# Eight-core attention and MLP layer: w_q's last half scaled ahead of the heads, the first values' products between the row maxima, and a job's low part in front of the step's maximum

## The edit

In the first block VectorE no longer takes the low part of w_kv_up's key half (GpSimd does, behind the normalised rows), and half of the patch for pad and separator rows goes from VectorE to ScalarE, with the weight scales in front of the other half. The values' matrix and w_q's last half are loaded before the residual copies, and both norms are taken in that block. In the main block w_q's last half is rounded right after the first key jobs and no longer at the end of slot 0; slot -1's jobs (values' products) alternate with head 1's maxima; ten instead of eight jobs use four banks; VectorE's low part of a finished job comes in front of the step's maximum. Marks of w_fc start one head earlier, u is split over two heads, and the chain of small operations in `scales` works on four columns at once.

```diff
-            ROUNDS = (slice(KVD, VALUES), slice(VALUES, Q_LAST), slice(Q_LAST, WO))
+            ROUNDS = (slice(KVD, VALUES), slice(VALUES, WO))
...
-                nth = n - Q_FIRST + 1
+                nth = n - KEYS + 1
...
+                    sp.dma_start(wv_f, w_kvu[:, VALUE_COLS].rearrange("p (k c) -> p k c", c=C)).then_inc(w_in[VALUES], 16)
+                    sp.dma_start(wq_f[:, :, NH * HD // 2:NH * HD], q_cols[:, 1]).then_inc(w_in[Q_LAST], 16)
                     sp.wait_ge(rows_patched, KT // 2)
 
                     for half in range(2):
                         for odd in range(2):
                             sp.dma_start(resid[BLK * half + odd:BLK * (half + 1):2, :, :],
                                          emb[BLK * half + BLK // 2:BLK * (half + 1), :, odd, :]).then_inc(resid_in, 16)
-                    sp.dma_start(wv_f, w_kvu[:, VALUE_COLS].rearrange("p (k c) -> p k c", c=C)).then_inc(w_in[VALUES], 16)
-                    sp.dma_start(wq_f[:, :, NH * HD // 2:NH * HD], q_cols[:, 1]).then_inc(w_in[Q_LAST], 16)
...
                     pool.wait_ge(xn_ready2, NG)
+                    weight_rest(pool, KEYS)
                     weight_rest(pool, Q_FIRST)
...
+                    dve.tensor_scalar(is_sep, back_odd, -1.0, None, ALU.is_equal).then_inc(kinds_ready, 1)
                     dve.wait_ge(consts_set, MEMSETS)
-                    for m in range(KT // 2):
-                        ins = dve.tensor_scalar(patch[:, m, :], pad_sep[:, 0, :], is_pad[:, m:m + 1], None, ALU.mult)
-                    then(ins)
-                    for m in range(KT // 2):
-                        ins = dve.scalar_tensor_tensor(patch[:, m, :], pad_sep[:, 1, :], is_sep[:, m:m + 1],
-                                                       patch[:, m, :], ALU.mult, ALU.add)
-                    then(ins)
+
+                    def separators():
+                        dve.wait_ge(pads_placed, KT // 2)
+                        for m in range(KT // 2):
+                            ins = dve.scalar_tensor_tensor(patch[:, m, :], pad_sep[:, 1, :], is_sep[:, m:m + 1],
+                                                           patch[:, m, :], ALU.mult, ALU.add)
+                        then(ins)
...
                             ins = dve.bn_stats(stats[:, 2 * m + 1, :], emb[:, m, 1, :])
-                            if m == 0:
-                                weight_low(dve, KEYS)
...
                     weight_scales(dve, then, 0)
+                    separators()
                     weight_low(dve, KVD)
                     statistics(0)
...
+                    act.wait_ge(kinds_ready, 1)
+                    act.wait_ge(pad_sep_in, 16)
+                    for m in range(KT // 2):
+                        act.activation(patch[:, m, :], pad_sep[:, 0, :], ACT.Copy,
+                                       scale=odd_kind[:, 1, m:m + 1]).then_inc(pads_placed, 1)
...
                     normalise(0)
-                    x_high(0)
                     root(1)
                     normalise(1)
+                    x_high(0)
                     x_high(1)
                     fast_weights()
-                    square_sum(act, squares, VALUES)
+                    for m in (VALUES, Q_LAST):
+                        square_sum(act, squares, m)
...
-            LEAD_JOBS = 8
+            LEAD_JOBS = 10
 
             def job_bank(n):
                 return 4 + n % 4 if n < LEAD_JOBS else 6 + n % 2
 
             def job_before(n):
 
-                return n - 4 if n < LEAD_JOBS else n - 2
+                return n - 4 if n < LEAD_JOBS + 2 else n - 2
...
-            FC_MARKED_AT = range(6, 6 + KH)
+            FC_MARKED_AT = range(5, 5 + KH)
             U_SUM_AT = 6
             WO_TOP_AT = (7, 9)
             WO_SPLIT_AT = (14, 15)
-            U_SPLIT_AT = 13
+            U_SPLIT_AT = (13, 14)
+            PR_DIAG_AT = 6
...
-                    pool.memset(u_parts[:, :, :, :], 0.0).then_inc(gaps_set, 1)
...
+                        if h == 0:
+                            pool.memset(u_parts[:, :, :, :], 0.0).then_inc(gaps_set, 1)
...
                     act.wait_ge(winv_ready, 2)
                     weight_high(act, VALUES)
                     job_high(("k", 0, 0))
                     job_high(("k", 0, 1))
-                    square_sum(act, junk, Q_LAST)
+                    weight_high(act, Q_LAST)
                     job_high(("q", 0, 0))
-                    norm_roots(act, 2, S_BANK + 1)
                     job_high(("k", 1, 0))
                     act.activation(expo[:, :], coef[:, BIAS:BIAS + 1], ACT.Exp)
...
-                        if s == 0:
-                            act.wait_ge(winv_ready, 3)
-                            weight_high(act, Q_LAST)
                         if s + 1 in WO_SPLIT_AT:
...
-                                           scale=winv[:, WO:WO + 1]).then_inc(wo_hi, 1)
+                                           scale=inverse[:, 0:1]).then_inc(wo_hi, 1)
...
-                    weight_scales(dve, then, 2)
                     for job in jobs_of(-1):
...
                         jobs = jobs_of(s)
                         for st in range(STEPS):
+                            if st >= 2 and st % 2 == 0 and st // 2 - 1 < len(jobs):
+                                job_low(jobs[st // 2 - 1])
                             if is_head(s + 2) and st < NM:
                                 maximum(s + 2, st)
                             if st == 1 and is_head(s - 2):
                                 normalise(s - 2)
-                            if st >= 2 and st % 2 == 0 and st // 2 - 1 < len(jobs):
-                                job_low(jobs[st // 2 - 1])
                             if st == 4 and ("top", 0, 0) in jobs:
...
-                        if g == 0 and h == 0:
-                            pe.wait_ge(norm_ready, 3)
                         if g == 0 and h in (0, 2):
...
-                                pe.wait_ge(w_rest, 3)
+                                pe.wait_ge(w_rest, 4)
...
                         if st < NM:
                             max_step(0, st)
                     score_step(0, MAXIMA)
-                    for st in range(NM):
-                        max_step(1, st)
-                    for job in jobs_of(-1):
-                        job_whole(job)
+                    for st in range(STEPS):
+                        job_part(jobs_of(-1)[st // 2], st % 2)
+                        if st < NM:
+                            max_step(1, st)
                     for s in range(NH + 2):
```

More of the change, by code:

```diff
@@ L186, in layer_kernel @@
             pad_sep_in = sem("pad_sep_in")
+            kinds_ready = sem("kinds_ready")
+            pads_placed = sem("pads_placed")
             rows_patched = sem("rows_patched")
@@ L402, in _ @@
                     dve.tensor_scalar(is_pad, back_odd, 0.0, None, ALU.is_equal)
-                    then(dve.tensor_scalar(is_sep, back_odd, -1.0, None, ALU.is_equal))
-                    dve.wait_ge(pad_sep_in, 16)
+                    dve.tensor_scalar(is_sep, back_odd, -1.0, None, ALU.is_equal).then_inc(kinds_ready, 1)
                     dve.wait_ge(consts_set, MEMSETS)
-                    for m in range(KT // 2):
-                        ins = dve.tensor_scalar(patch[:, m, :], pad_sep[:, 0, :], is_pad[:, m:m + 1], None, ALU.mult)
-                    then(ins)
-                    for m in range(KT // 2):
-                        ins = dve.scalar_tensor_tensor(patch[:, m, :], pad_sep[:, 1, :], is_sep[:, m:m + 1],
-                                                       patch[:, m, :], ALU.mult, ALU.add)
-                    then(ins)
+                    def separators():
[4 more added lines that the diff above has]
+                        then(ins)
                     def statistics(g):
@@ L644, in layer_kernel @@
             tops = sb(main, "tops", [P, NT], F32)
-            small = sb(main, "small", [P, 4], F32)
+            small = sb(main, "small", [P, NT], F32)
+            inverse = sb(main, "inverse", [P, NT], F32)
+            top_factors = sb(main, "top_factors", [P, NT], F32)
+            least_tops = sb(main, "least_tops", [P, NT], F32)
             S_BANK, M_BANK, O_BANK, J_BANK = 0, 2, 4, 6
@@ L678, in layer_kernel @@
             gaps_set = sem("gaps_set")
+            factors_set = sem("factors_set")
             scales_ready = sem("scales_ready")
@@ L827, in _ @@
                         if s == 1:
-                            sp.wait_ge(w_rest, 2)
+                            sp.wait_ge(w_rest, 3)
                             sp.dma_start(wfc_f[:, :, :], w_fc.rearrange("(k p) n -> p k n", p=P)).then_inc(wfc_in, 16)
@@ L847, in _ @@
                     for n in range(2):
-                        pool.wait_ge(w_rest, 2)
+                        pool.wait_ge(w_rest, 3)
                         pool.wait_ge(one_row_set, 1 + n)
@@ L890, in _ @@
                                                ALU.subtract).then_inc(lo_done, 1)
```

(47 more changed lines are left out.)

## What the kernel has to compute

```python
h = take(table, positions(tokens))                       # 4 x 1024 x 256
x = layernorm(h)
latent = x @ w_kv_down                                   # rank 128
k, v = split(latent @ w_kv_up)                           # 16 heads of 64
q = x @ w_q
y = softmax(causal(q @ k.T / 8)) @ v
h = h + y @ w_out
x2 = layernorm(h)
r = relu(x2 @ (ternary(w_fc) * scale_fc).T + gate * (x2 @ v.T @ fast_b.T @ u.T))
out = h + (r * r) @ (ternary(w_proj) * scale_proj).T
```

## Where the time went without the edit

| | |
|---|---|
| time, median of 3 | 240.16 us (238.19 to 244.26) |
| the profiled execution's own time | 238.27 us |
| its span, slowest core | 236.4 us (cores: 231.1 to 236.4) |
| PE busy | 176.7 us (75%) |
| DVE busy | 156.6 us (66%) |
| ACT busy | 127.3 us (54%) |
| POOL busy | 132.3 us (56%) |
| mean granted TensorE clock, cores | 0.929 to 0.956 |

### Its profile

How to read it: one execution, slowest core, us unless ns; L and a number is a source line. 1 busy time by engine, 2 the same in 40 slices (tenths; PEclk the granted TensorE clock), 3 DMA queues, 4 the chain that set the end, 5 groups by cost and what they waited for, 6 DMA issues and landing times. The chain is left out here.

```text
span 236.4 us, 5353 instructions; the slowest of 8 cores (231.1 to 236.4 us)
## 1 busy us (share of the span) xinstructions
PE 176.7 (75%) x2017; PEld 124.6 (53%) x2017; DVE 156.6 (66%) x415; ACT 127.3 (54%) x235; POOL 132.3 (56%) x175
## 2 busy tenths in 40 slices
PE   0302468979429799899998989998665988968781
PEld 0302322235216567668686676786554877836561
DVE  5589644687604887888988797788734324585555
ACT  2442547416604566577676775687388533245560
POOL 8820419900393657868878676788389910033450
PEclk9999999558956999999999999999799799999999
DMA  4691642554602598422344233431000000000002
GB/s 92 187 125 23 134 132 56 123 121 105 222 0 46 129 235 219 102 64 67 75 103 100 60 67 81 102 69 34 3 0 4 0 3 4 0 0 0 3 0 89
DMA packets 14541, 17.62 MB, mean 75 GB/s; under 512 B 3618, under 2 KB 10034, under 8 KB 14516
## 3 DMA queue, kind: packets, MB, share of 16 engines
q1 hardware_dynamic: 13604, 16.22, 28.1%
q0 software_dynamic: 320, 1.05, 2.9%
q10 hardware_dynamic: 592, 0.02, 0.2%
HBM read 6.78 MB, written 0.52 MB: 31 GB/s over the span
## 5 line engine op out<-in xcount | busy, mean ns | idle before, releaser
L888 POOL TENSOR_TENSOR prob_lo<-prob 128x448 f16<-128x448 f32 (+1 forms) x80 | 76.4, 966 | 29.5 <-ACT prob L975 29.1
L975 ACT ACTIVATE prob<-ps,coef 128x448 f32<-128x448 f32 (+1 forms) x80 | 59.0, 739 | 46.4 <-PE ps L1221 46.2
L1264 PE MATMUL ps<-v_hi,prob 128*128 128x65 f16 x320 | 40.4, 198 | 9.9 <-POOL prob_lo L888 9.9
L1265 PE MATMUL ps<-v_lo,prob 128*128 128x64 f16 x320 | 40.4, 197 | 0.0
L1264 PEld LDWEIGHTS ps<-v_hi,prob 128*128 128x128 bf16 x320 | 31.4, 100 | 14.6 <-issue 8.2
L1216 PE MATMUL ps<-q,k 128*128 128x512 f16 (+7 forms) x128 | 34.3, 296 | 0.7 <-DMA q<-max_row 0.7
L1267 PE MATMUL ps<-v_hi,prob_lo 128*128 128x65 f16 x256 | 34.2, 197 | 0.0
L1265 PEld LDWEIGHTS ps<-v_lo,prob 128*128 128x128 bf16 x320 | 30.0, 101 | 7.5 <-issue 0.8
L1075 DVE TENSOR_REDUCE part_max<-ps 128x1 f32<-128x512 f32 x32 | 22.0, 687 | 15.1 <-PE ps L1238 14.9
L1221 PE MATMUL ps<-q,k 65*128 65x448 f16 (+6 forms) x112 | 30.0, 281 | 0.0
L1238 PE MATMUL ps<-k,q 128*128 128x512 f16 (+1 forms) x84 | 27.5, 355 | 2.2 <-DVE row_max_all L1080 2.2
(11 more groups left out here) (231 smaller groups left out, 419.2 us busy)
## 6 DMA issues: line engine op xcount, KB each, us to landing
k<-k_pair SPq DMA_DIRECT2D x48, 128.0 KB, 2.4
q<-q_pair SPq DMA_DIRECT2D x48, 64.0 KB, 2.0
wq_f<-L_attn_w_q SPq DMA_DIRECT2D x2, 512.0 KB, 6.9
wpr_f<-L_ffn_w_proj SPq DMA_DIRECT2D x1, 1024.0 KB, 6.2
wfc_f<-L_ffn_w_fc SPq DMA_DIRECT2D x1, 1024.0 KB, 8.7
wo_f<-L_attn_w_out SPq DMA_DIRECT2D x1, 1024.0 KB, 6.8
wk_f<-L_attn_w_kv_up SPq DMA_DIRECT2D x1, 512.0 KB, 6.5
resid<-emb SPq DMA_DIRECT2D x4, 128.0 KB, 2.7
```

The lines of the kernel that those rows point to most:

```text
L888: pool.tensor_tensor(prob_lo[:, h % 2, span], prob[:, h % 2, span], prob[:, h % 2, :].bitcast(BF16)[:, 2 * span.start + 1:2 * span.stop:2] ...
L975: act.activation(prob[:, h % 2, g_at[g]:g_at[g] + g_width[g]], ps[:, S_BANK + n % 2, 0:g_width[g]], ACT.Exp, bias=coef[:, BIAS:BIAS + 1], ...
L1264: pe.matmul(dst, p_hi, v_hi[:, par, kt, a, :], start=(kt == 0), stop=False)
L1265: pe.matmul(dst[:, 0:HD], p_hi, v_lo[:, par, kt, a, :], start=False, stop=False)
```

## Expected

TensorE was taken to bound the heads from 75 us on, but not the lead or first values' products. Terms 6.8 + 2.5 + 2 + 1.3 + 1 = 13.6 us, less 1 us, from about 239 us gave 226.5 us, range 220 to 232.

## On the chip

Run time went down by 8.4%.

The changed kernel takes 221.64 us (median; 219.38 to 226.08) where the kernel before takes 240.51 us: a ratio of 0.9156, with a 95% interval of 0.903 to 0.9282. That is 20.3 us less by the ratio (17.3 to 23.3 by its interval).

A forecast was written before the change was run, and what follows sets the result against it.

The forecast's parts named there:

- GpSimd's wait for the half and TensorE's wait behind it: Start of values' products: rounding w_q's last half in the lead removes TensorE's waits of 5.57 and 1.21 us, 6.8 us.
- Half clock after the wait: After TensorE's wait for probabilities: 5.00 us at granted clock 0.50 takes half as long without the stop, 2.5 us.
- Values' products between the maxima: Lead: products put where TensorE waits for VectorE hide about 4 us; head 2's later-landing keys and queries leave 2 us.
- The first block: First block: VectorE gives up 1.27 us of w_kv_up's low part, so latent and main block start 1.3 us earlier.
- The low part in front of the maximum: Later heads: removes part of TensorE's 4.0 us of waits for v_lo; 1 us counted against new waits of the maxima.
- Weight loads that meet busier heads: Heads: 1 us taken off the gain because weight loads now meet busier heads.
- The last heads: No term of their own; the rest of the heads was called bound by TensorE, with its work unchanged.
- The way to slower: Each head: low part held up by ScalarE delays a maximum; 1.2 us lost in 16 heads, about 246 us; slower 0.02.

## Review

### Why the prediction was right, and where it fell short

The prediction said 226.5 us (220 to 232), faster; the kernel took 221.64 us, near the low end of the range, and two of its four executions, 219.38 and 219.63 us, lie below it. The main cause is the one it named. ScalarE now rounds w_q's last half in the lead (the slots before the first head) instead of at the end of the first head's slot, so GpSimd no longer takes the low parts of the first probabilities late, and TensorE no longer waits 6.8 us for them. The whole change is worth 20.3 us (ratio 0.9156), and this part 8.9 us of them: with it alone the kernel took 0.963 of the time before, and with it alone undone 0.9539. Of the rest, 7 us lie at the last heads, which the sum left out; one other term, 2 us for the values' products, brought nothing, so the errors cancelled in part.

- **GpSimd's wait for the half and TensorE's wait behind it, 6.8 us: right.** GpSimd works in order, so head 0's probabilities stood behind a weight that is first wanted for the ninth head's queries. With the half early TensorE's wait of 6.8 us for these low parts was gone and nothing took its place there. Left out was a small price in the lead, where TensorE now waits 1.5 us for the first queries behind the rounding; head 0's scores start 1.0 us earlier with the rounding moved back.
- **Half clock after the wait, 2.5 us: right in kind, a little small.** Before, TensorE runs at a granted clock of 0.50 (1.2 GHz of 2.4) for about 7 us after its wait, not only in the 5 us counted: some 3.5 us lost (an estimate, half of 7). Wait and clock together were counted as 9.3 us; from head 1's to head 3's transpose of the row maxima the kernel took 25.7 us before, 15.6 after and 16.0 with the half early alone. The Trainium skill ("TensorE: Matmul & The Clock Gate", What's actually happening) says that "the default state is throttled, and activity releases the throttle". The traces agree in so far as 0.50 follows the old wait, and 0.50 from 52 to 57 us on core 2 follows the new one of 3.37 us.
- **Values' products between the maxima, 2 us: this step failed.** The prediction took as hidden all of the 4 us from the start of these products to the first scores, less 2 us for DMAs. But those 4 us are mostly TensorE's own work, which stays; what can be filled is TensorE's waits for the maxima, and before the change they were 2.2 and 0.4 us (1.3 and 0.2 us on the slowest core). The scores did come earlier, 14.3 us after the main block's first product instead of 18.1, but the next product needs head 2's queries, whose DMA had not landed: a wait of 3.37 us, which the prediction had at 2 us. With the products put back behind the maxima that wait is gone, a wait of 2.2 us for the maxima is back, the clock is at 0.50 about as long, and the kernel took 218.68 us, no slower than with them moved.
- **The first block, 1.3 us for work that VectorE gives up ahead of the statistics: the stage agrees, the cause is argued.** The main block, which follows embeddings and latent, starts 1.4 us earlier (medians of 35.3 and 33.9 us), but first loads that land late scatter this start between cores by about 8 us, and no run isolated it.
- **The low part in front of the maximum, 1 us: right in kind, too small.** With the old order put back the steps of the middle heads sum to 2.0 us more, and TensorE waits 2.5 us for v_lo, the low part of the values, instead of 0.4. The new waits of the maxima that were subtracted did not come in these heads.
- **Weight loads that meet busier heads, 1 us taken off: not seen.** From head 3's to head 14's transpose the kernel took 1.3 us less than before, not more; no run took this term by itself.
- **The last heads: the term that was missing.** GpSimd's earlier marks of w_fc and its split of u over two heads, and VectorE's shorter chain of scales, belong to the change, and the sum left them out. The prediction was 4.9 us too high, and behind head 14's transpose the kernel gained 7 us. With the marks and u on their old schedule the stretch from head 15's transpose to the end took 59.5 us instead of 56.3 and the step from head 14's to head 15's 8.4 instead of 7.4, 4.2 us together; with the long chain of scales that step took 10.7 us instead of 7.4. The waits were to be read in the profile before: 1.8 us for fc_marks, 3.1 us for prob_lo, 2.2 us for row_max_all. The prediction called these heads bound by TensorE, from an average over a stretch in which they were not.
- **The way to slower did not come.** No step from head 4's to head 14's transpose grew with the low part in front. The step from head 3's to head 4's went from 7.6 to 8.1 us, but with the old order put back it took 8.0 us too.

One advice of the Trainium skill ("Perfetto Trace Analysis", Optimization Strategy) is what the sum needed: within each regime, find the gaps between the slices of the engine that matters, and what ends them. The prediction did this for the lead and the first heads and not for the last two, where this case's traces show 7.1 us of waits for fc_marks, prob_lo and row_max_all before the change (5.5 to 7.1 us by core), and 1.0 us for prob_lo with a new one of 1.2 us for ScalarE after it.

The parts add up roughly. From the main block's first key product to the end the kernel took 197.9 us before and 180.4 us after, 17.5 us less. One part undone at a time costs in this stretch: the half 8.9 us, marks and u 4.0, order of low parts 2.5, scales 2.2, values' products -1.0; together 16.6 us. The start of the main block adds 1.4 us. Each of these is the median of eight cores of one execution, and the cores of one execution differ by up to 6.4 us in this stretch, so the close sum is not itself a proof.

### What to carry to other kernels

Look in the queue of an engine that works in order for work that is wanted late but stands in front of work that is wanted now; here one instruction of 1.15 us on ScalarE, in the wrong place, cost 9 us through two other engines and the clock. Count the waits of the engine that bounds the kernel stage by stage, the last one too, and walk the whole diff against them. Before work is moved forward, ask whether what comes next has its data: if a DMA ends later, only the name of the wait changes.

### What the runs showed of the hardware

The length of a wait does not by itself give the time at the lower clock. Before the change TensorE waits 5.57 us, goes on at 68.31 us, and waits 1.21 us more; the windows show 0.50 from 70 to 75 us and 0.96 from 75 to 80 us, so about 7 us at the lower level (an estimate: 0.96 over 5 us is 0.4 us at half). After the change, with a wait of 3.37 us on core 2, ended at 51.91 us, they show 0.50 from 52 to 57 us and 0.92 to 62 us, so about 5.9 us. On core 5 of the same run the wait was 3.23 us, ended at 52.82 us, and the windows show

```profile
52.00:57.00 5.00, 4.18 (x24) 2.28 (x25) 2.43 (x5) 1.82 (x4) 0.93 (x1) 0.66 0.57 130
57.00:62.00 5.00, 5.00 (x51) 2.97 (x50) 4.01 (x12) 4.66 (x9) 4.34 (x5) 1.00 0.84 255
```

which is about 3.4 us at the lower level (an estimate: 0.66 over 5 us).

On some cores the first loads landed late: the two halves of w_q took a median of 9.0 us to land on core 0 and 7.3 us on core 2 of the same run, and the indirect embedding loads 14.6 against 6.8 us. Core 0 and core 1 began the main block 7 to 8 us later than core 2 and had the longest spans, 221.9 and 218.6 us against 213.7 us.
